# Graph attention kernel: a second mask for a third source tile, eight staging places for the adjacency, and the scaled bias moved

**Trace summary.** The page is one execution under the profiler, slowest core; times in us unless marked ns, Lnnn a source line. Parts: engine busy times, 40 slices in busy tenths (PEclk is TensorE's granted clock), DMA queues, the critical chain, the costliest instruction groups (busy, mean ns, idle before and its releaser), DMA issues.

```text
span 741.1 us, 23716 instructions
## 1 busy us (share of the span) xinstructions
PE 722.8 (98%) x10788; PEld 529.9 (72%) x10788; DVE 533.1 (72%) x763; ACT 469.2 (63%) x384; POOL 158.5 (21%) x195
## 2 busy tenths in 40 slices
PE   9995999999999999999999999999999999999997
PEld 5441798999999999999999996444444444444443
DVE  3367799999999989999898983899443323434434
ACT  0785899999999999999999912687321111000000
POOL 3073126221132221222221000455100000111101
PEclk9997999999999999999999999999999999999999
DMA  8997444434344324443233021222000000010111
GB/s 310 422 357 238 24 73 74 59 55 64 56 74 69 59 54 59 59 75 68 53 56 49 4 73 33 68 67 63 1 1 0 1 1 0 26 46 29 44 43 42
DMA packets 25122, 54.62 MB, mean 74 GB/s; under 512 B 2944, under 2 KB 7552, under 8 KB 22976
## 3 DMA queue, kind: packets, MB, share of 16 engines
q1 hardware_dynamic: 19040, 46.57, 18.8%
q0 software_dynamic: 4896, 4.46, 10.8%
q10 hardware_dynamic: 1088, 2.10, 0.8%
HBM read 62.16 MB, written 4.33 MB: 90 GB/s over the span
## 4 chain that ended last, share of the span: by engine, by line
PE 90%; DVE 4%; DMA 3%; ACT 2%; issue 1%; POOL 0%; POOLq 0%; DVEq 0%
PE pb L1217 29%; PE pb L1160 20%; PE pb L1102 14%; PE pb L1187 7%; PE pb L1016 5%; PE pb L1166 4%; PE pb L1168 4%; DMA big<-in_adj_turned 3%; PE pb L1145 2%; PE pb L1163 2%; DVE big L652 1%; DVE big L678 1%; ACT adjT L448 1%; PE pb L1182 1%; DVE adjT L670 1%
## 5 line engine op out<-in xcount | busy, mean ns | idle before, releaser
L458 ACT ACTIVATE big<-rows,room 128x2048 int8<-128x2048 f32 x177 | 336.8, 1995 | 0.0
L1160 PE MATMUL pb<-room,big 128*128 128x132 f16 x2712 | 176.4, 220 | 0.0
L1160 PEld LDWEIGHTS pb<-room,big 128*128 128x128 fp8e4 x2712 | 160.5, 97 | 0.0
L652 DVE TENSOR_TENSOR big<-big,adjT 128x512 uint32<-128x512 uint32 (+1 forms) x200 | 150.5, 795 | 8.2 <-ACT big L458 8.0
L1102 PE MATMUL pb<-room,adjT 128*128 128x66 f16 x3616 | 119.0, 195 | 0.2 <-issue 0.2
L1102 PEld LDWEIGHTS pb<-room,adjT 128*128 128x128 fp8e4 x3616 | 116.9, 98 | 0.4 <-issue 0.3
L1217 PE MATMUL pb<-big,S 128*128 128x512 f16 x512 | 110.7, 379 | 0.0
L1217 PE MATMUL pb<-big,adjT 128*128 128x512 f16 x496 | 107.2, 379 | 0.0
L647 DVE TENSOR_SCALAR big<-rows,negb 128x2048 uint8<-128x2048 f32 x79 | 100.3, 1283 | 6.1 <-DMA rows<-a_rows 6.1
L1217 PEld LDWEIGHTS pb<-big,S 128*128 128x128 fp8e4 x512 | 50.1, 98 | 60.7 <-issue 0.6
L1217 PEld LDWEIGHTS pb<-big,adjT 128*128 128x128 fp8e4 x496 | 48.5, 98 | 58.5
(11 more groups left out here) (142 smaller groups left out, 806.2 us busy)
## 6 DMA issues: line engine op xcount, KB each, us to landing
big<-in_adj_turned SPq DMA_DIRECT2D x16, 1024.0 KB, 10.5
rows<-a_rows SPq DMA_DIRECT2D x64, 256.0 KB, 3.4
S<-in_adj POOLq DMA_DIRECT2D x32, 128.0 KB, 5.5
room<-in_x SPq DMA_DIRECT2D x16, 256.0 KB, 2.6
out<-room SPq DMA_DIRECT2D x15, 256.0 KB, 2.0
seq<-in_x_turned SPq DMA_DIRECT2D x2, 1024.0 KB, 13.4
seq<-in_x_turned ACTq DMA_DIRECT2D x1, 1024.0 KB, 12.9
big<-in_L_gnn_W_out SPq DMA_DIRECT2D x4, 256.0 KB, 2.7
```

What stands on the lines that cost most here:

```text
L458: act.activation(masks[:, slot, t, :].bitcast(i8), rows[:, 1 - slot, :], ACT.Relu, bias=steepb[:, t, bass.ds(h, 1)], scale=STEEP).then_inc ...
L652: dve.tensor_tensor(m, m, adjT[:, t0:t1, :].bitcast(u32), ALU.bitwise_and).then_inc(masked, t1 - t0)
L1160: last = pe.matmul(bank[:, at:at + GC], mask.bitcast(fp8), vals[:, k, jb, 0:GC], start=False, stop=stop, skip_group_check=True)
```

**Old kernel.**

| what | value |
|---|---|
| measured, median of three runs | 744.37 us (742.69 to 744.52) |
| profiled execution, its own time | 742.92 us |
| span in the profile | 741.1 us |
| TensorE busy | 722.8 us, 98% |
| VectorE busy | 533.1 us, 72% |
| ScalarE busy | 469.2 us, 63% |
| chain that ended last, by engine | PE 90%; DVE 4%; DMA 3%; ACT 2% |

**Reference program.**

```python
N, D, H, DH, ALPHA = 2048, 512, 16, 32, 0.2        # adj: (N, N), zeros and ones, fp32
def _L0_gnn_ref(x, adj, W_seq, a1, a2, W_out, b_out):
    seq = (x @ W_seq).reshape(N, H, DH)
    score1 = jnp.einsum('nhd,d->hn', seq, a1)
    score2 = jnp.einsum('nhd,d->hn', seq, a2)
    scores = score1[:, :, None] + score2[:, None, :]
    scores = jax.nn.leaky_relu(scores, negative_slope=ALPHA)
    scores = scores + (1.0 - adj)[None, :, :] * MASK_VAL          # MASK_VAL = -65500
    attn = jax.nn.softmax(scores, axis=-1)
    hidden = jnp.einsum('hij,jhd->ihd', attn, seq).reshape(N, D)
    return jax.nn.elu(hidden @ W_out + b_out)
x = _layernorm(x + _L0_gnn_ref(x, adj, ...))
S = (adj + adj.T) * 0.5 + I                        # second layer
S = dinv[:, None] * S * dinv[None, :]              # dinv = rowsum(S) ** -0.5
x = _layernorm(x + (adj @ S) @ x)
```

**Modification.** The count of source tiles with a second mask, COMP, goes from 2 to 3. The third one's second mask, `third`, stands in `room`, where the scaled bias `steepb` stood; `steepb` now takes the place of the shifted scores `bcol`, once their exponentials are taken, and is computed from `negb`. The adjacency tiles 4 to 7 are staged in parts of `adjT` and `S8` that are not yet in use and tile 12 in the second row buffer, so that tile 8 is the first to wait for a place. The rows of the scores go to DRAM in one transfer instead of four, issued by GpSimd, which also issues the broadcast of head 0; the rows of head 1 are broadcast behind all adjacency tiles. Two of x's transfers come behind adjacency tiles, and the order of ScalarE's work in the front, of VectorE's last values and of TensorE's last row sums is changed with it.

```diff
@@ -16,7 +16,7 @@
 IW = GC
 WIDE = IPB - 1
 NACTS = (11, 12)
-COMP = 2
+COMP = 3
 FRONT_PIECES = 6
 PIECES = 2 * NB + 2
 PER_HEAD = 2
...
@@ -74,7 +75,7 @@
         seq = sb("seq", [P, NB, H, C], fp32)
         rows = sb("rows", [P, 2, N], fp32)
         room = sb("room", [P, 6336], fp16)
-        others = sb("others", [P, COMP, N], u8)
+        others = sb("others", [P, COMP - 1, N], u8)
         Nm = sb("Nm", [P, NB, C], fp32)
         Wt = sb("Wt", [P, NB, 2, C], fp32)
         up = sb("up", [P, NB, H], fp32)
...
@@ -103,14 +104,28 @@
         shift = sb("shift", [P, 4], fp32)
 
 
-        stage = big[:, 0:32 * K].bitcast(fp32).rearrange("p (s n) -> p s n", s=NST)
+        def stage(b):
+
+            if NST <= b < 2 * NST:
+                home, t = ((adjT, 8), (adjT, 12), (S8, 4), (S8, 8))[b - NST]
+                return home[:, t:t + 4, :].rearrange("p t n -> p (t n)").bitcast(fp32)
+            if b == LATE_STAGE:
+                return rows[:, 1, :]
+            return big[:, 8 * K * (b % NST):8 * K * (b % NST + 1)].bitcast(fp32)
+
+        def free_at(b):
+
+            if b < 2 * NST or b == LATE_STAGE:
+                return 0
+            return b - (2 * NST if b < 3 * NST else NST) + 1
 
         VN = NB * GC
         vals = room[:, 0:2 * VN].rearrange("p (s b c) -> p s b c", s=2, b=NB)
         spare = room[:, VN:]
         Rl = room[:, 2 * VN:2 * VN + 2 * NB * C].bitcast(fp32).rearrange("p (b c) -> p b c", b=NB)
         pick = room[:, 4608:5120].rearrange("p (c n) -> p c n", c=4)
-        steepb = room[:, 5312:5824].bitcast(fp32).rearrange("p (b h) -> p b h", b=NB)
+        steepb = bcol
+        third = room[:, 5280:5280 + N // 2].bitcast(u8)
         fill = spare[:, 0:N // 2].bitcast(u8).rearrange("p (c n) -> p c n", c=NG)
         sums16 = spare[:, N // 2:N // 2 + CH]
         wab = spare[:, N:N + 256].bitcast(fp32).rearrange("p (k n) -> p k n", k=KB)
...
@@ -153,14 +168,14 @@
         def by_bank(t):
             return t.rearrange("p (g i) c -> p g i c", g=NG)
 
-        a_dram = nc.dram_tensor("a_rows", (H, N), fp32, kind="Internal").ap()
+        a_dram = nc.dram_tensor("a_rows", (4, 2 * H, CH), fp32, kind="Internal").ap()
 
 
         w_in = [sem(f"w_in{k}") for k in range(KB)]
         a12_in = sem("a12_in")
         bias_in = sem("bias_in")
         x_in = [sem(f"x_in{k}") for k in range(len(XCUTS) - 1)]
-        adj_in = [sem(f"adj_in{k}") for k in range(NST)]
+        adj_in = [sem(f"adj_in{b}") for b in range(NB)]
         consts = sem("consts")
         ones_in = sem("ones_in")
         last_ones = sem("last_ones")
...
@@ -282,40 +299,38 @@
                 sp.dma_start(W[k], w_seq[k * P:(k + 1) * P, :]).then_inc(w_in[k], 16)
             sp.dma_start(a12[:, 0, :], a1.rearrange("(o d) -> o d", o=1).broadcast_to((P, DH))).then_inc(a12_in, 16)
             sp.dma_start(a12[:, 1, :], a2.rearrange("(o d) -> o d", o=1).broadcast_to((P, DH))).then_inc(a12_in, 16)
-            for q in range(4, len(XCUTS) - 1):
-                load_x(sp, q)
-
-            def first_rows(h):
-
-                for q in range(RQ):
-                    at = slice(q * (N // RQ), (q + 1) * (N // RQ))
-                    sp.dma_start(rows[:, h, at], a_dram[h:h + 1, at].broadcast_to((P, N // RQ))).then_inc(rows_in[h], 16)
-
-            for b in range(NB):
-                if b >= NST:
-                    sp.wait_ge(near_ok, b - NST + 1)
-                sp.dma_start(stage[:, b % NST, :], near_v[b]).then_inc(adj_in[b % NST], 16)
-                if b == 7:
-                    sp.wait_ge(abrow_ok, 1)
-                    for c in range(4):
-                        sp.dma_start(a_dram[:, c * CH:(c + 1) * CH], abrow[2 * H * c:2 * H * c + H, :])\
-                          .then_inc(arow_out, 16)
-                if b == 8:
-                    sp.wait_ge(arow_out, 64)
-                    first_rows(0)
-                if b == 11:
-                    first_rows(1)
+            def load_near(b):
+
+                if free_at(b):
+                    sp.wait_ge(near_ok, free_at(b))
+                sp.dma_start(stage(b), near_v[b]).then_inc(adj_in[b], 16)
+
+            load_near(0)
+            load_near(1)
+            load_x(sp, 4)
+            load_near(2)
+            load_x(sp, 5)
+            for b in range(3, NB):
+                load_near(b)
+
+            def load_rows(h, q):
+
+                at = slice(q * CH, (q + 1) * CH)
+                sp.dma_start(rows[:, h % 2, at], a_dram[q, h:h + 1, :].broadcast_to((P, CH))).then_inc(rows_in[h % 2], 16)
+
+            sp.wait_ge(near_ok, LATE_STAGE + 1)
+            sp.wait_ge(arow_out, 16)
+            for q in range(RQ):
+                load_rows(1, q)
             for h in range(H - 2):
                 if h == 0:
                     sp.wait_ge(first_masked, NG)
                 else:
                     sp.wait_ge(masked, NB * h)
                 for q in range(RQ):
-                    at = slice(q * (N // RQ), (q + 1) * (N // RQ))
                     if q:
-                        sp.wait_ge(rows_in[h % 2], 16 * (RQ * (h // 2 + 1) + q))
-                    sp.dma_start(rows[:, h % 2, at], a_dram[h + 2:h + 3, at].broadcast_to((P, N // RQ)))\
-                      .then_inc(rows_in[h % 2], 16)
+                        sp.wait_ge(rows_in[h % 2], 16 * (RQ * (h // 2 + h % 2) + q))
+                    load_rows(h + 2, q)
             sp.wait_ge(group_done, NG * H)
             for k in range(KB):
                 if k:
...
@@ -353,6 +368,12 @@
                 pool.wait_ge(w_in[k], 16)
             pool.wait_ge(a12_in, 32)
             times_a(pool, 0, wmul1)
+
+            pool.wait_ge(abrow_ok, 1)
+            pool.dma_start(a_dram.rearrange("c s n -> (c s) n"), abrow).then_inc(arow_out, 16)
+            pool.wait_ge(arow_out, 16)
+            pool.dma_start(rows[:, 0, :].rearrange("p (c n) -> p c n", c=4),
+                           a_dram[:, 0:1, :].rearrange("c o n -> o c n").broadcast_to((P, 4, CH))).then_inc(first_rows_in, 16)
 
             def first_values(before, j0, j1):
 
...
@@ -444,8 +465,8 @@
         @block.scalar
         def _(act):
             def near(b):
-                act.wait_ge(adj_in[b % NST], 16 * (b // NST + 1))
-                act.activation(adjT[:, b, :].bitcast(fp8), stage[:, b % NST, :], ACT.Copy, scale=ADJ1,
+                act.wait_ge(adj_in[b], 16)
+                act.activation(adjT[:, b, :].bitcast(fp8), stage(b), ACT.Copy, scale=ADJ1,
                                accum_out=rsum[:, b:b + 1], saturate=False).then_inc(near_ok, 1)
 
             def seq_out(b):
...
@@ -470,28 +491,26 @@
 
             for q in range(4):
                 load_x(act, q)
-            for b in range(4):
+            for b in range(5):
                 near(b)
             act.wait_ge(abrow_mm, 4)
             act.activation(abrow, pb[AB_BANK][:, :], ACT.Copy).then_inc(abrow_ok, 1)
-            seq_out(0)
-            seq_out(1)
-            for b in range(2, 6):
+            for b in range(6):
                 seq_out(b)
-            near(4)
+            near(5)
             seq_out(6)
-            near(5)
-            seq_out(7)
             act.wait_ge(e_in, 1)
             act.activation(vv[:, 1, :, :], bcol[:, :, :], ACT.Exp).then_inc(e_ok, 1)
             act.activation(vv[:, 0, :, :], bcol[:, :, :], ACT.Exp, scale=ALPHA).then_inc(e_ok, 1)
             act.activation(up[:, :, :], Wt[:, :, 0, 0:H], ACT.Exp, scale=ALPHA - 1.0).then_inc(e_ok, 1)
+            seq_out(7)
             near(6)
+            near(7)
             seq_out(8)
-            near(7)
+            act.wait_ge(near_ok, 2 * NST)
             near(8)
+            near(9)
             seq_out(9)
-            near(9)
             near(10)
             seq_out(10)
             near(11)
...
@@ -500,8 +519,8 @@
             near(13)
             seq_out(12)
             near(14)
+            near(15)
             seq_out(13)
-            near(15)
             act.wait_ge(sums_mm, 4)
             act.activation(sums16, pb[SUM_BANK][:, :], ACT.Copy).then_inc(sums_ok, 1)
             act.wait_ge(consts, 5)
...
@@ -510,7 +529,8 @@
                 act.activation(fill[:, c, :], pb[S_BANK + c][:, :], ACT.Relu, bias=adj8[:, 0:1],
                                scale=STEEP).then_inc(fill_ok, 1)
             seq_out(14)
-            act.wait_ge(rows_in[0], 16 * RQ)
+            act.wait_ge(first_rows_in, 16)
+            act.wait_ge(steep_ok, 1)
             compare(1, 0, 0)
             seq_out(15)
             compare(1, 1, 0)
...
@@ -527,7 +547,7 @@
             with act.Fori(0, H // 2 - 1) as hp:
                 for k, h0 in ((1, 1), (0, 2)):
                     late(1 - k, hp * 2 + h0)
-                    head(hp * 2 + h0, k, hp * (16 * RQ) + 16 * RQ * (1 + (h0 + 1) // 2), NACTS[k])
+                    head(hp * 2 + h0, k, hp * (16 * RQ) + 16 * RQ * (1 + h0 // 2), NACTS[k])
             late(0, H - 1)
             act.wait_ge(joined_ok, H)
             for g in range(NG):
...
```

(33 more changed lines are left out.)

**After the run.** Change in run time: -0.75%.

The changed kernel takes 737.65 us (median; 736.89 to 738.25) against 743.53 us of the kernel before beside it: ratio 0.9925, 95% interval [0.9898, 0.9952], or 5.9 us less. The spans of the two profiled executions are 741.1 and 735.8 us, 5.3 us apart.

The account below looks back on a forecast made before the run. It took adjacency transfers to bound the front and TensorE, never idle, to bound heads 1 to 15. Sum: 744.4 - 4.5 (front) - 3.3 (heads) + 0.8 (waits) + 0.6 (exclusive-or) = 738.0 us, range 732.5 to 743.5.

Parts of the forecast that it names:

- The forecast for the front: Before the heads: own places for eight tiles and a later second row broadcast save 4.5 us.
- what follows the last adjacency conversion keeps its length: Front: the stretch behind the last conversion, which started at 69.93 us, stays as long as before.
- The forecast's way to a slower time: Extra exclusive-or makes VectorE set heads at about 23.0 us, late scores cancel the front's gain: about 748 us; slower 0.08.
- The forecast for a head: Heads 1 to 15: narrower third-tile matmuls on TensorE save 0.22 us each, 3.3 us in 15 heads.
- the price of a product 132 columns wide: TensorE in the heads: 54.4 ns per matmul, from 19.9% of 741.1 us over 2712.
- second masks being dearer than slopes: TensorE, each head: sixteen second-mask matmuls cost a little more than the slopes they replace, cutting 0.28 to 0.22 us.
- The waits in the early heads: Early heads: VectorE's 44.85 us for two heads against TensorE's 45.1 is so tight that waits cost 0.8 us.
- The exclusive-or on the way to head 1: VectorE's added instruction for head 1 lies on the chain at 110.50 us and costs 0.6 us.

**Why the prediction was right in its sum and wrong in two of its terms.**

**The main cause.** The kernel became 5.9 us faster (743.53 to 737.65 us) because TensorE, which hardly has an idle moment in heads 1 to 15, has less to do in each: the profile shows 22.77 us a head before and 22.43 us after, 4.86 us from head 1 to the output projection. With only the heads' part of the change the kernel took 739.4 us against 743.6 us; with only the front's part it took 742.4 us. With VectorE's new exclusive-or made but TensorE's work left as before, a head took 22.77 us again.

**The forecast for the front failed.** It gave the front 4.5 us, from places for eight tiles and a later second broadcast, and said that what follows the last adjacency conversion keeps its length. (It took 410 GB/s as the rate of the page's full slices; the fullest slice has 422 GB/s, a small difference.) In the two traces the last conversion came only 2.1 us earlier, and even that is hardly beyond the scatter: it started at 67.17 to 69.94 us in three traces with the old order of loads and at 67.77 to 69.11 us in five with the new one. What follows it did not keep its length: 8.0 us to the first fill before, 10.1 us after.

The step left out VectorE. The forecast followed one arrival, the adjacency, to the first fill (the instructions that complete the adjacency's code, without which no mask can be cut), but on VectorE the fill stands behind head 0's comparisons, which need head 0's score rows. These landed at 55.95 us instead of 47.28 us: the broadcast was issued 1.3 us later (41.17 us) and took 14.76 us instead of some 7.4 us. VectorE has 22 us of work between the rows and the first fill; it had 8 us to spare there before and now had none. The fill started at 77.89 us, before at 77.92 us. The forecast's way to a slower time had late scores in it: ScalarE did copy them 2.8 us later (33.38 against 30.61 us), behind the conversion of one more tile, and the front gained next to nothing, but the heads did not become slower.

Variants of the kernel bear this out. With that one transfer issued from ScalarE's queue it took 18.4 us, and everything behind it moved by just its delay: 4.1 us at the rows, the fill and head 1. With three of VectorE's fourteen comparisons of head 0 cut short the fill came 1.6 us earlier (76.26 us), and VectorE then waited for ScalarE's threshold; with the same work left out of the kernel before it stayed at 77.83 us.

What the front did give, 1.2 us with the front's part alone (interval 0.1 to 2.5 us), fits the 1.1 us by which three fills in one row shorten the way from the first fill to the cut, but is too uncertain to confirm it. Why the broadcast took longer is not isolated. The new places let adjacency tiles go ahead of it; the change also made one transfer of 1 MB on GpSimd's queue out of four of 256 KB on SyncE's, and no run put the four back. With the last five tiles held back it still took 11.8 us. The Trainium skill, "DMA: Bandwidth & Descriptors", section "Queues, rings and completion order", says that a DMA engine takes the queues that have work for it in turn, packet by packet. That would fit a broadcast which is neither stuck behind the tiles nor free of them; the trace shows its duration, not the order of packets.

**The forecast for a head was too small: 0.22 us, measured 0.34 us.** The term was mis-sized in three places of about equal weight: the price of a product 132 columns wide, 0.06 us that it set for second masks being dearer than slopes, and products that become 33 wide, which it left out. The price was wrong by its divisor. The forecast divided a line's time on the chain of waits by all 2712 instructions of that line, but the 192 of head 0 were not on the chain. (In the shares below the lines stand for these: before, L1160 is the product 132 columns wide, L1102 the slopes, L1145 the second masks, L1163, L1166 and L1168 products 66 wide with masks, L1171 and L1173 those 33 wide; after, L1186, L1127, L1171, then L1189, L1192 and L1194, then L1197 and L1199.) One head read by itself gives better unit costs. Its chain before (22.77 us), and after (22.44 us):

```profile
by line: PE pb L1160 43.1%; PE pb L1102 31.6%; PE pb L1166 7.9%; PE pb L1168 7.8%; PE pb L1145 4.5%; PE pb L1163 3.3%; PE pb L1173 0.9%; PE pb L1171 0.7%; PE pb L1089 0.1%
```
```profile
by line: PE pb L1186 40.7%; PE pb L1127 29.9%; PE pb L1194 7.4%; PE pb L1192 7.4%; PE pb L1171 6.9%; PE pb L1189 5.0%; PE pb L1199 1.4%; PE pb L1197 1.2%; PE pb L1114 0.1%
```

A product of 132 columns takes 43.1% of 22.77 us over 168, 58.4 ns, not 54.4 ns. One of 66 columns takes 31.3 ns in the mask loop (3.3% over 24) and 32.1 ns as a slope (31.6% over 224); as a second mask 32.3 ns (6.9% of 22.44 us over 48), so putting second masks in the place of slopes costs next to nothing, and not the 0.06 us. One of 33 columns takes 24.3 ns (2.6% of 22.44 us over 24; the shares are rounded, so this is good to about 1 ns): the eight that become narrow give back 8 x 7.7 ns. Together 12 x 27.1 + 8 x 7.7 = 387 ns by these units, against 340 ns measured; the 47 ns between them stay open. The Trainium skill, "TensorE: Matmul & The Clock Gate", section "Back-to-back issue gap", gives N/2.4 + 2.5 ns for N columns as the gap of an isolated matmul at the higher clock, and about 25 ns as the least. The estimates by that page are 57.5, 30 and 25 ns for these three widths, and the trace agrees within 2.3 ns. The same section has about 81 ns for 128 columns in a sustained stream; here a stream with 132 columns runs at 58.4 ns, and the measurement decides.

**The waits in the early heads did not come.** The forecast set 0.8 us of waits against the gain, because VectorE would have 44.85 us of work for two heads of 45.1 us. After the change every head from head 1 on takes 22.43 us. VectorE is busy for 22.3 us of them, and TensorE has no idle time there.

**The exclusive-or on the way to head 1 was right.** 0.6 us were counted; it is the difference between 38.11 and 37.50 us from fill to head 1 with and without it in the changed front, and between 39.23 and 38.64 us in the front of before.

**The sum.** Forecast 738.0 us, measured 737.65 us. The gain of the front was put 3.3 us too high (4.5 against 1.2 us) and that of the heads, with waits that didn't come, 2.4 us too low (2.5 against 4.9 us); the two misses nearly cancel. The sum also started from 744.4 us, where the kernel before took 743.53 us beside the changed one, which works the other way. So the nearness of the total is luck, and no evidence for its terms.

**What to carry to other kernels.**

When a front is made faster by sending more transfers at once, follow each small transfer that some engine waits for: its landing can become later by more than the large ones gain (here 8.7 us against 2.1 us). Idle time of an engine ahead of a join (here 8 us) says how much later its own input may come before it leads; that number belongs into the sum. Read unit costs from one steady period with a known count of instructions, and not from shares of the whole chain over counts that hold instructions off the chain.

**What the runs showed of the hardware.**

- Where TensorE paused ahead of head 1, waiting for masks, its granted clock sometimes fell afterwards from 1.00 to 0.50, the lower of its two levels (1.2 of 2.4 GHz), for some 3 us, and the head took 1.5 us more. With the heads' part alone the pause was 3.1 us and the clock fell (0.50 from 115 to 118 us; the stretches below mix both levels):

```profile
core 0: us, PE busy (x) PEld busy (x) DVE busy (x) ACT busy (x) POOL busy (x), PEclk, DMA share, GB/s
110.00:113.00 3.00, 1.59 (x51) 1.47 (x47) 3.00 (x4) 3.00 (x3) 3.00 (x1) 1.00 0.64 44
113.00:116.00 3.00, 1.32 (x28) 1.32 (x29) 3.00 (x6) 3.00 (x3) 3.00 (x1) 0.83 0.06 23
116.00:119.00 3.00, 3.00 (x50) 3.00 (x48) 2.96 (x6) 3.00 (x2) 2.91 (x3) 0.60 0.25 88
```

  It fell also after 1.9 us (exclusive-or made but not used), 2.0 us (three comparisons cut short in the kernel before) and 2.35 us (broadcast from ScalarE's queue). It did not after 0.9 us (the changed kernel, where it had fallen to 0.50 from 87 to 90 us, behind waits in head 0), 1.3 us (the front alone), 1.7 us (the kernel before) and twice 2.35 us (tiles held back; three comparisons cut short in the changed kernel). So the length of the pause alone does not decide it. That it is a part of the scatter between executions of one kernel is likely and not shown.
- The clock also falls in the front. In the trace of before TensorE waited 8.9 us for the last conversion, and its clock was 0.50 from 70 to 75 us, while the work ahead of ScalarE's threshold ran; the threshold started 7.2 us behind the last conversion. In the changed kernel the wait was 2.2 us, the clock was back at 1.00 by 74 us, and it was 6.2 us. In two traces of variants of the changed kernel in which the clock stayed at 1.00 it was 5.7 and 4.7 us. So a part of the earlier threshold can be the clock's and not the adjacency's.
- One broadcast of 1 MB to 128 partitions from GpSimd's queue took 13.3 to 15.4 us among adjacency transfers in four traces (14.8 us in the changed kernel), 18.4 us from ScalarE's queue, and 11.8 us while the transfers in all fell to 8 GB/s. Its last part is slow even on nearly empty DMA engines; why stays open. The same rows in four transfers of 256 KB from SyncE's queue took 7.4 us each.
- Products of 33 columns take 24.3 ns against 31.3 to 32.3 ns for 66: halving the width saves about a quarter there, and 46% from 132 to 66 (58.4 to 31.3 ns).
